# Routing stage of a sequence-mixer and mixture-of-experts layer: ranks and placing in two banks, the shared second half three slots later

### What does this kernel compute?

```python
logits = xt @ gate_w.T
topk_w, topk_idx = jax.lax.top_k(softmax(logits), 3)        # then normalised to sum 1
h = einsum('td,efd->etf', xt, fc1_w) + fc1_b                # every expert
a = gelu(h[..., F:]) * h[..., :F] * geglu_mult              # F = 256
y = einsum('etd,te->td', einsum('etf,edf->etd', a, fc2_w) + fc2_b, comb)
hs = xt @ s_fc1_w.T + s_fc1_b                               # the shared expert, FS = 512
ys = (gelu(hs[..., FS:]) * hs[..., :FS] * s_geglu_mult) @ s_fc2_w.T + s_fc2_b
return x + y + ys
```

### What was edited?

Ranks go to bank 3 and the late logits to bank 4, so that `place` alone has bank 7. The shared second half is shifted by `BEHIND = 3` slots; the loop has 21 slots instead of 19. ScalarE's `one_hot(s-2, 0)` now stands ahead of `rows_into`. The scaling of the second weights goes from four operations on GpSimd to 30 on ScalarE. The table of tiles is made within the loop (slot 18), and its 16 products stand in slot 19 ahead of the last `fc2`. There is room for all 16 `tile_hot`.

```diff
+            tile_hot[HOTS:] = [xnT[0:COLS, k, 0:XT] for k in range(GROUPS - HOTS)]
-            SLOTS_ALL = GROUPS + 3
+            BEHIND = 3
+            SLOTS_ALL = GROUPS + BEHIND + 2
...
# gpsimd
-                        if 0 <= s - 9 < 4:
-                            pool.wait_ge(w2_loaded, 16 * (1 + W2N))
-                            scale_w2(s - 9)
# tensor
                     def rank(g):
                         pe.wait_ge(seen_made, GT * (g + 1))
                         wait(pe, rank_read, g)
-                        wait(pe, out_kept, g - 3)
-                        pe.matmul(bank[0:E, 7, 64 + g:65 + g], ...
+                        pe.matmul(bank[0:E, 3, 64 + g:65 + g], ...
...
                     def place(g, h):
                         if h == 0:
-                            wait(pe, rank_read, min(g + 3, GROUPS))
                             wait(pe, out_kept, g)
...
+                    def place_tile(g):
+                        pe.wait_ge(tiles_hot, g + 1)
+                        pe.wait_ge(out_kept, g + 1)
+                        pe.matmul(bank[:, 5, 0:XT], ids_placed[g], tile_hot[g], ...
                     for s in range(SLOTS_ALL):
+                        j = s - BEHIND - 1
...
-                        if s == GROUPS + 2:
-                            spread_blocks()
                         if 0 <= s - 3 < GROUPS:
                             place(s - 3, 0)
                             place(s - 3, 1)
-                        if 0 <= s - 1 < GROUPS:
-                            fc2(s - 1, 0)
+                        if s == GROUPS + 1:
+                            spread_blocks()
+                        if s == GROUPS + 3:
+                            for g in range(GROUPS):
+                                place_tile(g)
+                        if 0 <= j < GROUPS:
+                            fc2(j, 0)
                         if s < GROUPS:
                             rank(s)
-                        if 0 <= s - 1 < GROUPS:
-                            fc2(s - 1, 1)
+                        if 0 <= j < GROUPS:
+                            fc2(j, 1)
# scalar
+                    def scale_w2(e):
+                        if e == 0:
+                            act.wait_ge(w2_loaded, 16 * (1 + W2N))
+                        for k in range(KD):
+                            of_e = w2[:, k, e * D:(e + 1) * D]
+                            last = act.activation(of_e, of_e, ACT.Copy, scale=wmul[:, k, e:e + 1])
+                        last.then_inc(w_scaled, 1)
...
-                        if s < GROUPS:
-                            gelu(KS * s)
-                            gelu(KS * s + 1)
-                        if 0 <= s - 1 < GROUPS:
-                            rows_into(s - 1, 0)
-                            rows_into(s - 1, 1)
+                        j = s - BEHIND
+                        if 0 <= j < GROUPS:
+                            gelu(KS * j)
+                            gelu(KS * j + 1)
                         if 0 <= s - 2 < GROUPS:
                             one_hot(s - 2, 0)
+                        if 0 <= j - 1 < GROUPS:
+                            rows_into(j - 1, 0)
+                            rows_into(j - 1, 1)
...
+                        if 0 <= s - 6 < 10:
+                            scale_w2(s - 6)
+                            if s - 6 + 10 < E:
+                                scale_w2(s - 6 + 10)
# vector
-                        if 0 <= s - 2 < GROUPS:
-                            add_out(s - 2, 0)
-                            add_out(s - 2, 1)
+                        j = s - BEHIND
+                        if 0 <= j - 2 < GROUPS:
+                            add_out(j - 2, 0)
+                            add_out(j - 2, 1)
                         if 0 <= s - 4 < GROUPS:
                             keep_out(s - 4)
...
-                    keep_out(GROUPS - 1)
-                    tiles_of_blocks()
+                        if s == GROUPS + 2:
+                            tile_of_blocks()
+                            hot_tiles()
```

More of the change, by code:

```diff
@@ L1539, in _ @@
                             store_late(e)
-                        if 0 <= s - 2 < GROUPS:
[L1541 to L1545, removed]
+                        j = s - BEHIND
+                        if 0 <= j - 2 < GROUPS:
+                            store_xm(j - 2)
+                        if 2 <= j < GROUPS:
+                            load_xm(j)
+                        for q in range(KS * (j + 1), KS * (j + 2)):
+                            if HIDS <= q < GROUPS * KS:
                                 load_hid(q)
@@ L1563, in rstds @@
                         pool.tensor_tensor(off[:], minus_mean[:], rstd[:], ALU.mult).then_inc(off_made, 1)
[L1565 to L1569, removed]
                     pool.memset(earlier, 1.0).then_inc(earlier_made, 1)
@@ L1612, in turn @@
                         wait(pe, xnT_made, n)
+                        wait(pe, logits_kept, n)
                         for k in range(KD):
@@ L1622, in logits @@
                             for k in range(KD):
-                                last = pe.matmul(bank[:, 3, i * (E + 1):i * (E + 1) + E], xnT[:, k, i * P:(i + 1) * P],
+                                last = pe.matmul(bank[:, 4, i * (E + 1):i * (E + 1) + E], xnT[:, k, i * P:(i + 1) * P],
                                                  gate[:, k, :], start=(k == 0), stop=(k == KD - 1))
@@ L1629, in rank @@
                         wait(pe, rank_read, g)
-                        wait(pe, out_kept, g - 3)
-                        pe.matmul(bank[0:E, 7, 64 + g:65 + g], seen[g % 2][:, 0, :], ones[:, 0:1], start=True, stop=True)
+                        pe.matmul(bank[0:E, 3, 64 + g:65 + g], seen[g % 2][:, 0, :], ones[:, 0:1], start=True, stop=True)
                         if g == GROUPS - 1:
-                            pe.matmul(bank[0:E, 7, 65 + g:66 + g], seen[0][:, 0, :], ones[:, 0:1], start=True, stop=True)
-                        pe.matmul(bank[:, 7, 0:GT * E], earlier, taken[g % 2].rearrange("p i e -> p (i e)"),
+                            pe.matmul(bank[0:E, 3, 65 + g:66 + g], seen[0][:, 0, :], ones[:, 0:1], start=True, stop=True)
+                        pe.matmul(bank[:, 3, 0:GT * E], earlier, taken[g % 2].rearrange("p i e -> p (i e)"),
                                   start=True, stop=False)
-                        pe.matmul(bank[:, 7, 0:GT * E], ones[:], seen[g % 2][:].rearrange("p i e -> p (i e)"),
+                        pe.matmul(bank[:, 3, 0:GT * E], ones[:], seen[g % 2][:].rearrange("p i e -> p (i e)"),
                                   start=False, stop=True).then_inc(ranked, 1)
@@ L1651, in spread_blocks @@
                         pe.wait_ge(blocks_made, 1)
-                        wait(pe, logits_kept, LATE)
+                        wait(pe, rank_read, GROUPS)
                         pe.matmul(bank[0:COLS, 3, FULL:FULL + 2 * GROUPS + 1], same_expert, blocks_at[:], start=True, stop=True)
@@ L1685, in _ @@
                     pe.wait_ge(earlier_made, 2)
+                    def place_tile(g):
+                        pe.wait_ge(tiles_hot, g + 1)
+                        pe.wait_ge(out_kept, g + 1)
+                        pe.matmul(bank[:, 5, 0:XT], ids_placed[g], tile_hot[g], start=(g == 0), stop=(g == GROUPS - 1))\
+                          .then_inc(tile_hot_read, 1)
                     for s in range(SLOTS_ALL):
+                        j = s - BEHIND - 1
                         for n in late_at(s, 1):
@@ L1777, in _ @@
                     for s in range(SLOTS_ALL):
-                        if s < GROUPS:
-                            gelu(KS * s)
-                            gelu(KS * s + 1)
-                        if 0 <= s - 1 < GROUPS:
-                            rows_into(s - 1, 0)
-                            rows_into(s - 1, 1)
+                        j = s - BEHIND
+                        if 0 <= j < GROUPS:
+                            gelu(KS * j)
+                            gelu(KS * j + 1)
                         if 0 <= s - 2 < GROUPS:
                             one_hot(s - 2, 0)
-                        if s < GROUPS:
-                            gelu(KS * s + 2)
+                        if 0 <= j - 1 < GROUPS:
+                            rows_into(j - 1, 0)
+                            rows_into(j - 1, 1)
+                        if 0 <= j < GROUPS:
+                            gelu(KS * j + 2)
                         for e in fc1_at(s):
@@ L1791, in _ @@
                             copy_xnT(n)
-                        if s < GROUPS:
-                            gelu(KS * s + 3)
+                        if 0 <= j < GROUPS:
+                            gelu(KS * j + 3)
                         if 0 <= s - 2 < GROUPS:
@@ L1807, in _ @@
                                 act.wait_ge(late_stored[c], 16 * (LATE_SLOTS // 2))
-                            act.wait_ge(glu_made, KS * GROUPS)
                             load_b1(0)
```

(29 more changed lines are left out.)

### What did one profiled run look like?

One profiled execution on the slowest core, in us unless ns is written; L12 is line 12 of the kernel. 1 busy time (PEld: TensorE's weight loads), 2 busy tenths in 40 slices (PEclk: granted clock), 3 DMA queues, 4 the chain that ended last, 5 costly groups with the idle time before them and its releaser, 6 DMA issues. The chain is left out here.

```text
span 1681.4 us, 25339 instructions
## 1 busy us (share of the span) xinstructions
PE 1416.6 (84%) x5868; PEld 908.3 (54%) x5868; DVE 1162.8 (69%) x2487; ACT 974.5 (58%) x1780; POOL 968.9 (58%) x861
## 2 busy tenths in 40 slices
PE   6883558888898898298689677999999999999995
PEld 3331445555455555166467564666666666666663
DVE  5663999999999999365755544446666666666665
ACT  6886758778877876267578672333333333333331
POOL 6886879789788785200300003666666666666662
PEclk9997558999999999698889987999999999999998
DMA  3754234674763652786667533243544544544554
GB/s 135 266 193 180 88 138 125 240 245 145 260 210 116 206 181 102 258 300 246 231 222 272 208 125 118 86 138 127 174 151 156 168 156 157 175 151 151 174 155 145
DMA packets 98876, 297.33 MB, mean 177 GB/s; under 512 B 18096, under 2 KB 19120, under 8 KB 98608
## 3 DMA queue, kind: packets, MB, share of 16 engines
q1 hardware_dynamic: 74512, 223.44, 38.5%
q0 software_dynamic: 19968, 54.55, 9.4%
q10 hardware_dynamic: 4256, 17.71, 2.9%
HBM read 183.98 MB, written 111.67 MB: 176 GB/s over the span
## 5 line engine op out<-in xcount | busy, mean ns | idle before, releaser
L2156 PE MATMUL bank<-arena_dt,xgT 128*128 x832 | 393.9, 596 | 0.1
L708 POOL TENSOR_TENSOR state<-arena_x,b_all 128x1024 f32<-128x1024 f32 x128 | 301.2, 2368 | 56.2 <-issue 43.0
L2121 POOL DMA_INDIRECT choice_out<-ye,ids x208 | 206.0, 990 | 163.1 <-DVE ye L2256 160.1
L809 DVE TENSOR_TENSOR_SCAN state<-bank,state 128x1024 f32<-128x1024 f32 x128 | 291.1, 2275 | 5.3 <-POOL state L708 4.9
L2242 DVE TENSOR_TENSOR hid<-bank,arena_x 128x512 f32<-128x512 f32 x208 | 143.8, 692 | 183.8 <-PE bank L2156 183.8
L2222 ACT ACTIVATE gluT<-bank 128x256 f32<-128x256 f32 x208 | 79.9, 384 | 321.4 <-PE bank L2165 319.8
L728 PE MATMUL bank<-ident,state 128*128 128x128 f32 x1024 | 185.9, 323 | 90.5 <-DVE y_acc L818 54.2
L728 PEld LDWEIGHTS bank<-ident,state 128*128 128x128 f32 x1024 | 154.7, 212 | 166.0 <-DVE state L809 105.8
L2112 POOL DMA_INDIRECT xg<-x_norm,tokens x208 | 202.6, 974 | 70.7 <-issue 61.0
L750 PE MATMUL bank<-arena_x,arena_dt 128*128 128x512 f32 x416 | 208.2, 624 | 24.3 <-ACT arena_dt L619 14.7
L2173 PE MATMUL bank<-arena_x,gluT 128*128 x832 | 213.9, 380 | 0.0
(11 more groups left out here) (216 smaller groups left out, 2137.7 us busy)
## 6 DMA issues: line engine op xcount, KB each, us to landing
b_all<-bc_rows SPq DMA_DIRECT2D x64, 512.0 KB, 4.4
hid_rows<-arena_dt SPq DMA_DIRECT2D x52, 512.0 KB, 5.2
hidr<-hid_rows SPq DMA_DIRECT2D x48, 512.0 KB, 4.6
y_in<-choice_out SPq DMA_DIRECT2D x32, 768.0 KB, 4.8
xin_in<-in_x SPq DMA_DIRECT2D x16, 512.0 KB
x_skip<-xin_in SPq DMA_DIRECT2D x16, 512.0 KB, 2.7
x_norm<-arena_x SPq DMA_DIRECT2D x16, 512.0 KB, 5.3
xm<-x_mid SPq DMA_DIRECT2D x16, 512.0 KB
```

The source lines that it names most:

```text
L708: pool.tensor_tensor(state[j % STATES][:, :, here], gT4[:, :, b % KEEP, here], b_all[j % BUFS][:, here].unsqueeze(1).to_broadcast([P, KD, ...
L809: dve.tensor_tensor_scan(h, decay(k), h, 0.0, ALU.mult, ALU.add).then_inc(scanned, 1)
L2121: pool.indirect_dma_start(out=choice_out, out_offset=bass.IndirectOffsetOnAxis(ap=ids[:, j:j + 1], axis=0), in_=ye[c][:], in_offset=None). ...
L2156: last = pe.matmul(bank[:, 2 + s, :], xgT[s][:, k, :], w1[:, k, ds(e_no * (2 * F), 2 * F)], start=(k == 0), stop=(k == KD - 1))
```

### What were the times without the change?

| what | value |
|---|---|
| time, median of 3 runs | 1680.57 us (1679.9 to 1680.75) |
| the profiled execution: time, span | 1683.1 us, 1681.4 us |
| granted TensorE clock, mean | 0.921 |
| PE, DVE, ACT, POOL busy in the span | 84%, 69%, 58%, 58% |
| DMA issue that begins the next stage's first gather | 1022.55 us |

### What did the forecast say?

TensorE's order of work was taken to bound the routing stage. Terms +8 - 12 - 20 - 6 + 25 gave -5 us, taken as -8 us with further rank waits falling: 1672 us, range 1660 to 1686.

### Faster or slower?

Change in run time: +0.33%.

The changed kernel takes 1684.68 us (median of 15 runs, 1683.18 to 1690.24), the kernel before 1680.52 us (15 runs, 1675.01 to 1682.75): a ratio of 1.0033, with a 95% interval of 1.0023 to 1.0043. The change makes the kernel slower by about a third of a per cent.

A forecast was written before the change was run, and what follows sets the result against it.

The forecast's parts named there:

- the new wait: TensorE's shared half waits for ScalarE's residual rows, 0.58 us for a half, which now stand behind the first one-hot.
- the period: Full slot of the routing stage, place to place: 16.67 us becomes 17.55 us, so nine intervals lose about 8 us.
- further waits for the ranks: Waits that VectorE's ranks cause beyond the analysed slot, 5.59 us in slot 15, fall too; -5 us becomes -8 us.
- up to `place` of slot 3: Four shared halves and the wait ahead of the first leave the fill; first place some 20 us earlier.
- slot 3 to slot 4: The slot behind the first place, still without a shared half, is 6 us shorter.
- hold-up of VectorE: GpSimd's scaling holds up VectorE's small operations for most of 13.62 us; the change gets 12 us back.
- slot 15 to the last operation of the table: Stage end, from slot 15's place to the last table operation: 52 us becomes 77, so 25 us are lost.
- The fill: Stretch before the first place: losing four shared halves and a wait brings that place some 20 us earlier.
- The end: From slot 15's place to the last table operation: three more slots of about 15 us and other work, 25 us lost.
- the tile products: Part of the work after slot 15's place, put at 8 us of the 77.
- The middle: Full slots: nine intervals lose about 8 us, while removing GpSimd's hold-up of VectorE gives 12 us back.
- The opposite case that I named: Fill gives only 5 us, ScalarE's order adds 1 us to ten slots: about 1695 us; slower had chance 0.20.

### Why was the prediction right or wrong?

**The main cause.** The kernel got slower, by 0.33% (interval 0.23% to 0.43%), because the change also put ScalarE's filling of the residual bank behind the first one-hot half. TensorE's shared product then waited in 14 slots, 3.73 us in 13 of them and 51.4 us in all, and mostly ran its first half at a lower clock afterwards. With that order alone put back the kernel took 1632.2 us, 2.7% less than the kernel before; so this order costs about 51 us (0.0305 of 1680 us, by the two ratios), and the rest of the change gains some 46 us.

**Direction wrong, and the wait seen.** I forecast 1672 us with a range of 1660 to 1686; 1684.68 us lies within it, on the slower side of the kernel before. I had found the new wait and summed a period of 17.55 us for a full slot. Where the clock held, the trace shows 17.70 us (from the `place` at 754.95 to the one at 772.65 us).

**The term that was mis-sized: the period.** The sum took 16.67 us for a slot of the kernel before and 17.55 us for one of the changed kernel: 0.9 us more in nine intervals, 8 us. Between the `place` of slot 4 and that of slot 15, without the one interval in which GpSimd's scaling fell, ten intervals took 18.07 us each on average before and 19.39 us after: 1.3 us more, 13 us. Both periods were too short, and the clock is a large part of that. The slot that I worked from was one where the `place` at its start had not waited, so the clock stood in neither side of my sum.

In the changed kernel nine of the eleven first shared halves of slots 4 to 14 took 5.38 us or more instead of 3.69 us, 18.2 us in all (the excess over 3.65 us, summed). With products that compute nothing put into the wait the kernel took 1663.19 us, about 20 us less: that is what the clock costs the changed kernel. It is not what the clock adds against the kernel before, which paid most of it elsewhere. Its `place` took 43.6 us in the same eleven slots, where that of the changed kernel took 30.7 us: 4.3 to 5.5 us in each slot where it had waited 2.17 us or more. Its late norm and first half took another 2.9 us more. From the `place` of slot 4 to that of slot 15, the kernel before first (PE busy is TensorE's busy time, PEclk the granted clock):

```profile
core 0: us, PE busy (x) PEld busy (x) DVE busy (x) ACT busy (x) POOL busy (x), PEclk, DMA share, GB/s
756.74:966.89 210.15, 167.33 (x802) 133.20 (x802) 123.70 (x440) 147.20 (x360) 15.24 (x8) 0.89 0.67 236
...
733.36:946.60 213.24, 170.29 (x803) 132.66 (x801) 110.64 (x427) 159.24 (x389) 2.02 (x6) 0.91 0.65 231
```

So TensorE was busy for 3 us more on the same work, which is about what the clock adds in this stretch, and idle for as long as before (42.8 and 43.0 us). By my sum the idle time was to fall, by 4 us or, with the further waits for the ranks, by 7 us. It stayed because a wait of 3.73 us for ScalarE in every slot took the place of the waits for VectorE.

**The sum, term by term**, from the two traces:

| stretch | predicted | measured |
|---|---|---|
| up to `place` of slot 3 | -20 us | -18.8 us |
| slot 3 to slot 4 | -6 us | -4.6 us |
| slot 4 to slot 15: period +8, hold-up of VectorE -12 | -4 us | +3.1 us |
| slot 15 to the last operation of the table | +25 us | +24.8 us |
| further waits for the ranks | -3 us | none to be seen apart |
| sum | -8 us | +4.5 us |

The fill and the end came as forecast. The end is in part luck: its three slots took 48.4 us instead of 45 us, and the tile products 5.6 us instead of 8 us. The middle is off by 7 us, or 10 us with the last row but one, behind which stood one row, a wait of 5.59 us in slot 15. In the middle the one interval in which GpSimd's scaling fell went from 29.44 to 19.39 us, a gain of 10 us for the 12 us expected; all the other intervals together lost 13 us for the 8 us expected. Of the 12.5 us between -8 and +4.5 us, the period makes 5 us, the further waits 3 us, the hold-up 2 us, and the other rows together 2.5 us.

**The hold-up of VectorE: right in size, wrong in its reason.** I forecast 12 us from the move of the scaling to ScalarE, and 10 us came. With the scaling put back on GpSimd the kernel took 1687.49 us, not told apart from the changed kernel by the intervals of the ratios. So the rest of the change was enough to take the hold-up off the path: `place` no longer stands behind VectorE's reading of the ranks, and in the slot where GpSimd multiplied TensorE waited for VectorE only 1.38 us, at `rank`. VectorE itself was held up as before: an operation of 12 columns took 3.03 us instead of 0.17 us and ended when GpSimd's multiplication did. The Trainium skill, SBUF — State Buffer, section "Who interferes with whom", states that VectorE and GpSimd share one pair of ports as an exclusive lock; these rows agree with it.

**The opposite case that I named** (a fill bound by loads, and ScalarE's longer order adding 1 us to each of ten slots, for 1695 us, where its own terms give 1698 to 1701 us) came about in part: the fill gave nearly all of its 20 us, but the ten slots became 1.3 us longer each instead of 0.9 us. Of the 51 us that the order on ScalarE costs, about 20 us are the clock behind the wait. On this the Trainium skill, TensorE: Matmul & The Clock Gate, section "HAM oscillation — how this bites in real kernels", describes a loop in which a wait in each round makes each round start at the lower clock. The trace agrees for most slots (granted clock 0.68 in the half after the wait, 1.00 in the next half), though two of those eleven halves ran at full speed after the same wait.

### What carries over to other kernels?

When a change frees an engine from one wait, follow the order of each engine that feeds it and ask what now stands ahead of the operation it needs next; a move of two lines on ScalarE turned a gain of 2.7% into a loss of 0.3%. Price a wait of TensorE in a loop with what it makes of the work behind it: here 31 of the 51 us were the idle time and its chain, and 20 us the clock. Price the same in the kernel before, or the comparison is wrong: from slot 4 to slot 15 the clock cost the changed kernel 18 us, but the kernel before some 16 us. And before moving work off an engine, ask whether the result of that engine is still on the path once the rest of the change is in.

### What did the runs show of the hardware that was not expected?

- Short waits went with a lower clock in the kernel before, too: after 2.17 us of idle time its `place` took 4.52 and 4.55 us in slots 12 and 13 (granted clock 0.62 and 0.61), where it takes 2.78 us at full clock. The changed kernel's waits of 3.73 us gave 5.38 us in most slots, and 3.69 us in two. What decides between the two was not tried. Two rows of the kernel before, and the two of the changed kernel that kept full speed:

```profile
913.67 4.52 PE L1646 MATMUL bank<-b 128*120 128x128 f32 x24 [2.17 <-DVE b L1890]
...
931.50 4.55 PE L1646 MATMUL bank<-b 128*120 128x128 f32 x24 [2.17 <-DVE b L1890]
...
761.46 3.69 PE L1669 MATMUL bank<-sw,sglu 128*128 128x256 f32 x16 [3.73 <-ACT bank L1743]
...
839.98 3.69 PE L1669 MATMUL bank<-sw,sglu 128*128 128x256 f32 x16 [3.73 <-ACT bank L1743]
```

- Products without use, 3.29 us of them per slot, held the granted clock at 1.00 and brought the 512 instructions of `fc2` from 137.9 to 116.8 us.
- With the order put back, TensorE and ScalarE were both busy for over 99% of a slot (13.80 and 13.73 of 13.80 us) while the DMA engines had a share of 0.85, and neither `fc2` nor `place` became longer by it.
